# A gated layer in seven-product block form: a new order of the products, and output by adding stores onto a copy of x

## What was changed

The product M6 (weight set 6, operand set 5) moves from the seventh place to the fourth, so the seventh product is now M5; the banks, the waits, the exchange of the operand sets and the order of VectorE's work follow it. The load of set 5 is issued first instead of last, and the operand sums `BUILD` stand at earlier steps for the second token half. VectorE's products of the context are taken out of `epilogue` into a function of their own.

In the last pass x is no longer loaded. GpSimd copies x from `xq` to `out` in DRAM during the gate and up quads (16 copies of 1 MB), and the last pass adds the gated tile to `out` with a store with `accum_op=ADD` from GpSimd's queue, one of 1 MB for each quad (two of 512 KB for the last). VectorE writes the gated product straight into the accumulator's tile. The accumulator's tiles rotate over three buffers instead of two, the third one being the former buffer of x.

```diff
 
-STEPS = [(0, 3, 0, True), (1, 4, 1, True), (2, 2, 2, True), (3, 1, 0, False),
-         (4, 0, 1, False), (5, 6, 2, False), (6, 5, 3, True)]
-
-BUILT = {0: 2, 1: 4, 2: 6, 5: 8, 6: 10}
-
-WSUMS = [(2, 0, 3, False), (3, 0, 1, False), (4, 2, 3, False), (5, 1, 3, True), (6, 2, 0, True)]
+STEPS = [(0, 3, 0, True), (1, 4, 1, True), (2, 2, 2, True), (6, 5, 3, True),
+         (3, 1, 0, False), (4, 0, 1, False), (5, 6, 2, False)]
+STEP_OF = {w: s for s, (w, _b, _r, _f) in enumerate(STEPS)}
+
+BUILT = {0: 2, 1: 4, 2: 6, 3: 8, 6: 10}
+
+WSUMS = [(2, 0, 3, False), (6, 2, 0, True), (3, 0, 1, False), (4, 2, 3, False), (5, 1, 3, True)]
...
@@ -296,12 +297,16 @@
         FINAL = (12, 21, 11, 22)
         fin = lambda n: n - 2 * (J_D + 24)
 
+        def pb(n):
+
+            return prev[n % 2] if part(n) < 3 else (xl[:], prev[0], prev[1])[fin(n) % 3]
+
         def wait_prev(e, n, p):
 
             if part(n) < 3:
                 e.wait_ge(s_pl[n % 2].h, 16 * PREV_LOADS[n])
             else:
-                e.wait_ge(s_pt[n % 2][PLACE[p] // 2].h, 16 * (fin(n) // 2 + 1))
+                e.wait_ge(s_pt[fin(n) % 3][PLACE[p] // 2].h, 16 * (fin(n) // 3 + 1))
 
         blk = gctx.enter_context(nc.Block("main"))
 
...
             def load_acc(n):
-                if part(n - 2) < 3:
-                    e.wait_ge(s_pst[n % 2].h, 16 * PREV_STORES[n - 2])
                 if part(n) < 3:
+                    if part(n - 2) < 3:
+                        e.wait_ge(s_pst[n % 2].h, 16 * PREV_STORES[n - 2])
                     e.dma_start(prev[n % 2], acc_d[n % 16]).then_inc(s_pl[n % 2].h, 16)
                     return
+                i = fin(n)
+                if i == 0:
+                    for b in range(2):
+                        e.wait_ge(s_ss[b].h, 16 * 8)
+                elif i <= 2:
+                    e.wait_ge(s_pst[i - 1].h, 16 * PREV_STORES[2 * J_D + 46 + i - 1])
+                else:
+                    e.wait_ge(s_po[i % 3].h, 16 * (i // 3))
                 for g in range(2):
-                    if part(n - 2) == 3:
-                        e.wait_ge(s_po[n % 2][g].h, 16 * (fin(n - 2) // 2 + 1))
                     c = slice(g * 1024, g * 1024 + 1024)
-                    e.dma_start(prev[n % 2][:, c], acc_d[n % 16][:, c]).then_inc(s_pt[n % 2][g].h, 16)
+                    e.dma_start(pb(n)[:, c], acc_d[n % 16][:, c]).then_inc(s_pt[i % 3][g].h, 16)
 
             def load_fin(n, g):
                 c = slice(g * 1024, g * 1024 + 1024)
                 if fin(n) >= 1:
                     e.wait_ge(s_fo.h, 4 * (fin(n) - 1) + 2 * g + 2)
-                elif g == 0:
-                    for i in range(2):
-                        e.wait_ge(s_ss[i].h, 16 * 8)
-                e.dma_start(xl[:, c], xq_d[fin(n)][:, c]).then_inc(s_fl[g].h, 16)
                 e.dma_start(sl[:, c], s_d[fin(n)][:, c]).then_inc(s_fl[g].h, 16)
-
-            def store_out(n, g):
-                c = slice(g * 1024, g * 1024 + 1024)
-                e.wait_ge(s_fo.h, 4 * fin(n) + 2 * g + 2)
-                e.dma_start(out_d[fin(n)][:, c], prev[n % 2][:, c]).then_inc(s_po[n % 2][g].h, 16)
-
-            def store_last(n, t):
-                c = slice(t * 512, t * 512 + 512)
-                e.wait_ge(s_fo.h, 4 * fin(n) + t + 1)
-                e.dma_start(out_d[fin(n)][:, c], prev[n % 2][:, c]).then_inc(s_po[n % 2][t // 2].h, 16)
 
             def load_b(f, h):
 
@@ -427,7 +424,7 @@
                     src = lambda c, half: (z_d if f == 1 else ctx_d)[h, c, half]
                 else:
                     src = lambda c, half: y_d[h, c][:, (f - 3) * 8192 + half * 4096:(f - 3) * 8192 + (half + 1) * 4096]
-                for b, half, c, step in ((1, 1, 1, 3), (0, 0, 0, 4), (6, 1, 0, 5), (5, 0, 1, 6)):
+                for b, half, c, step in ((5, 0, 1, 3), (1, 1, 1, 4), (0, 0, 0, 5), (6, 1, 0, 6)):
                     e.wait_ge(s_mm.h, 7 * last + step + 1)
                     e.dma_start(b5d[:, b, h].rearrange("p k t -> p (k t)"), src(c, half)).then_inc(s_bl[(b, h)].h, 16)
...
@@ -462,8 +459,6 @@
                 if kind(n) == "d" and part(n) == 3:
                     for g in range(2):
                         load_fin(n, g)
-                        if fin(n) >= 1:
-                            store_out(n - 1, g)
                 if n + 1 < NQ and kind(n + 1) == "d" and part(n + 1) >= 1:
                     load_acc(n + 1)
                 store_z(n, 1)
@@ -493,11 +488,8 @@
                 elif n % 4 == 3:
                     load_raw(nxt + 1, 1)
                     load_wd(nxt + 2, 0)
-            for t in range(4):
-                store_last(NQ - 1, t)
-            for i in range(2):
-                for g in range(2):
-                    e.wait_ge(s_po[i][g].h, 16 * (9 if i == (NQ - 1) % 2 else 8))
+            for i in range(3):
+                e.wait_ge(s_po[i].h, 16 * (7 if i == 0 else 5))
 
         @blk.gpsimd
...
                 for w, a, b, sub in WSUMS:
                     if j >= 2 and u == 0:
-                        e.wait_ge(s_mm.h, 7 * last_quad(j - 2) + w + 1)
+                        e.wait_ge(s_mm.h, 7 * last_quad(j - 2) + STEP_OF[w] + 1)
...
@@ -519,13 +511,26 @@
 
                 e.dma_start(wdb_d[i // 2, i % 2], wd_d[i // 2, i % 2]).then_inc(s_wdc.h, 16)
 
+            def copy_x(i):
+
+                e.dma_start(out_d[i], xq_d[i]).then_inc(s_xc.h, 16)
+
+            def add_out(n, g):
+                if n < 0 or kind(n) != "d" or part(n) < 3:
+                    return
+                if fin(n) == 0:
+                    e.wait_ge(s_xc.h, 16 * 16)
+                e.wait_ge(s_fo.h, 4 * fin(n) + (2 if g == 0 else 4))
+                c = slice(0, 2048) if g is None else slice(g * 1024, g * 1024 + 1024)
+                e.dma_start(out_d[fin(n)][:, c], pb(n)[:, c], accum_op=ALU.add).then_inc(s_po[fin(n) % 3].h, 16)
+
             def accumulate(n):
                 if n < 0 or kind(n) != "d" or part(n) == 0:
                     return
                 for p, src, done_ in ((11, qb, s_c11), (22, vr, s_c22)):
                     wait_prev(e, n, p)
                     e.wait_ge(done_.h, n + 1)
-                    dst = prev[n % 2][:, at(p)]
+                    dst = pb(n)[:, at(p)]
                     s_pa.inc(e.tensor_tensor(dst, dst, src[n % 2], op=ALU.add))
 
             def sums0(m):
@@ -583,14 +588,20 @@
                 scaled(n)
                 if 2 * J_UG <= n < 2 * J_WO and n % 2 == 1:
                     cast_wd((n - 2 * J_UG) // 2)
+                    if n % 8 == 1:
+                        copy_x((n - 2 * J_UG) // 8)
                 if n % 4 == 0 and n >= 4:
                     wsum(nxt - 1, 1)
                 elif n % 4 == 2:
                     wsum(nxt, 0)
                 elif n % 4 == 3:
                     wsum(nxt, 1)
+                add_out(n - 1, None)
+                if n % 4 == 3:
                     wsum(nxt + 1, 0)
             accumulate(NQ - 1)
+            add_out(NQ - 1, 0)
+            add_out(NQ - 1, 1)
 
         @blk.tensor
         def _(e):
...
@@ -645,8 +656,8 @@
                             e.wait_ge(s_b0.h, 4 * (h + 1))
                         elif s <= 2:
                             e.wait_ge(s_b2.h, 8 * (h + 1) + s - 2)
-                        elif s >= 5:
-                            e.wait_ge(s_b0e.h, 4 * h + 2 * (s - 4))
+                        elif s in (3, 6):
+                            e.wait_ge(s_b0e.h, 4 * h + (2 if s == 3 else 4))
                     elif n - 2 * h in FIRST_QUAD and s in BUILT:
                         e.wait_ge(s_bb.h, 20 * (FIRST_QUAD[n - 2 * h] - 1) + 10 * h + BUILT[s])
                     if s == 0:
@@ -657,15 +668,15 @@
                     elif s == 2 and n >= 1:
                         e.wait_ge(s_q.h, n)
                         wait_done(e, 12, n - 1)
-                    elif s == 3:
-                        e.wait_ge(s_m3.h, n + 1)
-                    elif s == 4:
-                        e.wait_ge(s_w.h, n + 1)
-                    elif s == 5:
-                        e.wait_ge(s_v.h, n + 1)
-                    elif s == 6 and n >= 1:
+                    elif s == 3 and n >= 1:
                         e.wait_ge(s_r.h, n)
                         wait_done(e, 21, n - 1)
+                    elif s == 4:
+                        e.wait_ge(s_m3.h, n + 1)
+                    elif s == 5:
+                        e.wait_ge(s_w.h, n + 1)
+                    elif s == 6:
+                        e.wait_ge(s_v.h, n + 1)
                     for k in range(8):
                         ins = e.matmul(bank(n, role)[:], wring[j % 2][:, w * 1024 + k * 128:w * 1024 + (k + 1) * 128],
                                        b5d[:, b, h, k, :], start=(first and k == 0), stop=(k == 7),
...
-                    e.wait_ge(s_gm.h, m)
+                    e.wait_ge(s_fo.h, m)
                 et = 2 * (job(n) - (J_D + 24)) + p // 10 - 1
```

(88 more changed lines are left out.)

## The program it belongs to

```python
xn = layernorm(x)
q, k, v = xn @ Wq.T + bq, xn @ Wk.T + bk, xn @ Wv.T + bv
context = (elu(q) + 1) * cumsum((elu(k) + 1) * v, axis=1) * 128 ** -0.5
s = context @ Wo.T + bo
z = fwht(xn * SU_ug) / 64
up, gate = z @ W_up.T * (Wscale_up * 64), z @ W_gate.T * (Wscale_gate * 64)
h = fwht(silu(gate) * up * SU_dp) / 64
g = silu(h @ W_down.T * (Wscale_dp * 64))
return x + s * g
```

## Where the time went without the edit

| | |
|---|---|
| Time, median of 3 runs | 3559.67 us (3547.49 to 4125.63) |
| The profiled execution | 3557.83 us, span of its slowest core 3556.2 us |
| Spans of the eight cores | 3518.4 to 3556.2 us |
| Busy share: PE, DVE, ACT, POOL | 94%, 56%, 36%, 56% |
| Matmuls `ps<-bset,wring` | 14336, 3268.9 us busy |
| Sums of weights on GpSimd `wring<-raw` | 1280, 1743.3 us busy |
| DMA | 582.56 MB, mean 164 GB/s |

### Its profile

One profiled execution on the slowest core, in us unless ns is written; L12 is line 12 of the kernel. 1 busy time (PEld: TensorE's weight loads), 2 busy tenths in 40 slices (PEclk: granted clock), 3 DMA queues, 4 the chain that ended last, 5 costly groups with the idle time before them and its releaser, 6 DMA issues.

```text
span 3556.2 us, 53333 instructions; the slowest of 8 cores (3518.4 to 3556.2 us)
## 1 busy us (share of the span) xinstructions
PE 3355.1 (94%) x15296; PEld 1509.2 (42%) x15296; DVE 2008.7 (56%) x2632; ACT 1264.3 (36%) x2143; POOL 1985.4 (56%) x1535
## 2 busy tenths in 40 slices
PE   3999999989999999999999999999999999999776
PEld 2444344434444444444444444444444444344333
DVE  7787667786444444444444444455363554746766
ACT  6445444433232333333232333333344323222332
POOL 5666445554565545545565555554554666867453
PEclk9999889999999999999999999999999999999988
DMA  7346655553444444443444444354353556657788
GB/s 252 130 140 185 169 168 169 158 197 104 140 126 123 119 131 137 121 131 112 142 125 125 119 131 134 119 163 177 131 190 125 214 203 234 243 207 278 211 239 231
DMA packets 176534, 582.56 MB, mean 164 GB/s; under 512 B 18560, under 2 KB 104832, under 8 KB 131712
## 3 DMA queue, kind: packets, MB, share of 16 engines
q1 hardware_dynamic: 151904, 524.35, 43.5%
q0 software_dynamic: 2048, 33.56, 6.1%
q10 hardware_dynamic: 22304, 21.26, 2.6%
HBM read 465.85 MB, written 180.36 MB: 182 GB/s over the span
## 4 chain that ended last, share of the span: by engine, by line
PE 80%; DMA 8%; DVE 6%; issue 3%; ACT 1%; SPq 1%; POOL 0%; DVEq 0%; ACTq 0%; POOLq 0%
PE ps L670 76%; DMA out<-f 3%; PE ps_s L619 2%; DVE bset L921 2%; DMA raw<-wj 1%; DMA f<-acc 1%; PE ps_s L624 1%; DMA wbf<-wdb 1%; DVE stats L1008 1%; DVE f L982 1%; DVE sl L1000 1%; DMA stg<-x 0%; DVE re L943 0%; DMA bset<-x 0%; PE ps_s L616 0%
## 5 line engine op out<-in xcount | busy, mean ns | idle before, releaser
L670 PE MATMUL ps<-bset,wring 128*128 128x512 bf16 x14336 | 3268.9, 384 | 71.2 <-DVE bset L921 36.5
L514 POOL TENSOR_TENSOR wring<-raw 128x512 bf16<-128x512 f32 x1280 | 1743.3, 1389 | 1266.6 <-PE ps L670 1082.0
L670 PEld LDWEIGHTS ps<-bset,wring 128*128 128x128 bf16 x14336 | 1414.3, 99 | 1819.3 <-issue 227.5
L859 ACT COPY stg<-ps 128x512 f32<-128x512 f32 x256 | 149.5, 584 | 1112.3 <-PE ps L670 1112.2
L1058 DVE TENSOR_TENSOR stg<-ps,stg 128x512 f32<-128x512 f32 x256 | 176.5, 689 | 580.3 <-PE ps L670 571.2
L1067 DVE TENSOR_TENSOR stg<-ps,stg 128x512 f32<-128x512 f32 x256 | 176.9, 691 | 281.1 <-PE ps L670 275.6
L812 ACT CAST wring<-raw 128x512 bf16<-128x512 f32 x512 | 284.5, 621 | 32.6 <-DMA raw<-wj 28.9
L1088 DVE TENSOR_TENSOR stg<-stg,ps 128x512 f32<-128x512 f32 x256 | 174.3, 681 | 139.5 <-PE ps L670 139.4
L529 POOL TENSOR_TENSOR f<-f,stg 128x512 f32<-128x512 f32 x96 | 127.9, 1343 | 212.3 <-DVE stg L1097 95.1
L800 ACT COPY raw<-ps_s 128x512 f32<-128x512 f32 x256 | 149.5, 587 | 269.9 <-PE ps_s L624 249.6
L1105 DVE TENSOR_TENSOR stg<-ps,stg 128x512 f32<-128x512 f32 x240 | 165.1, 688 | 142.0 <-PE ps L670 142.0
(11 more groups left out here) (70 smaller groups left out, 1313.2 us busy)
## 6 DMA issues: line engine op xcount, KB each, us to landing
raw<-wj SPq DMA_DIRECT2D x192, 1024.0 KB, 6.1
acc<-f SPq DMA_DIRECT2D x48, 1024.0 KB, 4.2
wdb<-wd POOLq DMA_DIRECT2D x64, 512.0 KB, 6.5
y<-yst SPq DMA_DIRECT2D x256, 128.0 KB, 2.2
wbf<-wdb SPq DMA_DIRECT2D x64, 512.0 KB, 6.8
bset<-y SPq DMA_DIRECT2D x32, 1024.0 KB, 9.4
f<-acc SPq DMA_DIRECT2D x32, 1024.0 KB, 6.0
z<-zhl SPq DMA_DIRECT2D x64, 256.0 KB, 4.2
```

Of the source, the lines that this page charges most:

```text
L514: s_ws.inc(e.tensor_tensor(wring[j % 2][:, w * 1024 + u * 512:w * 1024 + (u + 1) * 512], raw[u][:, a * 512:(a + 1) * 512], raw[u][:, b * 5 ...
L670: ins = e.matmul(bank(n, role)[:], wring[j % 2][:, w * 1024 + k * 128:w * 1024 + (k + 1) * 128], b5d[:, b, h, k, :], start=(first and k == ...
```

## Timing with the edit

Faster: a run takes 1.2% less time than it did.

The changed kernel took 3512.82 us (median of 4 runs, lowest 3507.17) beside 3557.59 us for the kernel before. The ratio is 0.988 with a 95% interval of 0.9855 to 0.9905, so it is about 1.2% faster. The predicted 3513 us was met, but several terms of its sum were not, as the experiments show.

What follows compares the result with a forecast made beforehand. TensorE was taken to bound the kernel nearly everywhere, except the last pass and the operand-set exchange. Sum: 3559.7 - 27 (output) - 20 (exchange) - 4 (clock) + 4 (last store) = 3513 us, range 3480 to 3548.

Steps and rivals of the forecast that it cites:

- the bound: Nearly the whole kernel: TensorE is the limit, busy all 100 us from 3100 to 3200 us, about 12.9 us a quadrant step.
- 16 MB copy of x: Copy of x to the output in DRAM: runs while TensorE is the limit and costs nothing.
- the last store: End of the kernel: the last adding store lands later than a plain one, a loss of about 4 us.
- the output, 27 us: Last pass over W_down, sixteen steps: surplus of 38 us over TensorE's limit, of which 27 us were taken as gain.
- The buffer's chain: Last pass: store lands after 9.04 us, then the load into the same buffer takes 6.58 us; 15.3 us a step.
- the wait for weight loads behind the stores: Sync queue: weight loads stood behind waits for stores and cost TensorE 25.6 us; the change was to end this.
- the exchange, 20 us: Exchange of operand sets: TensorE waited 36.5 us for sums; loading the first sum's operands first and earlier sums gain 20 us.
- The 4 us for a steadier clock: TensorE's granted clock: it dips less after the change, a gain of 4 us.

## Afterwards

### Why the time came out as predicted, and where the prediction was wrong all the same

**The main cause.** The kernel became 1.2% faster mainly because VectorE's sums of the operand sets for the second token half are now done before TensorE wants them. Before, the last four of them ran inside the quad that used them, and TensorE waited 33 to 38 us by core for sums; now it waits about 10 us. With only these sums moved, and the old order of products, loads and output, quads 192 to 240 took 634.2 us instead of 650.2 (632.5 with the full change) and the whole kernel had a ratio of 0.9892 (0.9796 to 0.9987) to the kernel before, beside 0.988 for the full change. The output part alone had a ratio of 0.9984, which is no measurable gain, and the new order alone (with its earlier sums) 0.9923. By stages, as medians over the cores, the change won 30 us at the exchanges of operand sets up to quad 240 and 28 us in the last pass, and lost 23 us in the stage of k, v and q and 3 us at the end.

**Right: the bound.** The forecast took TensorE as the limit nearly everywhere and the change as acting where it stands idle. From quad 56 to 176 nothing changed (1503.4 and 1502.2 us), and the 16 MB copy of x within it was free.

**Right: the last store.** About 4 us were set against the adding store at the end; the end behind the start of the last quad went from 30.0 to 33.1 us.

**Wrong in size: the output, 27 us.** The forecast timed the last pass by the chain of a store's landing and the load behind it, 15.3 us a quad near the end, against 12.9 us in which TensorE is the limit. The quads of that pass took 17.4 us each before (260.8 us for fifteen), so there was more to win, yet the output part won less. Alone it brought 11.9 us in the last pass and cost 2.9 us behind it, 9 us in all; on top of the new order also 9 us (242.3 to 232.5 us, and 32.2 to 33.1 us). The buffer's chain was rightly named: with two buffers instead of three the changed kernel lost 30 us. So was the wait for weight loads behind the stores: in the last pass it fell from 19.8 to 3.2 us with the output alone. What was left out is a new wait that took its place, TensorE's for ScalarE's casts of weights, none before and 27.2 us with the output alone (22.1 us with the full change). VectorE's gating product, 0.69 us long as a rule, lasts 10.1 to 10.7 us at three quads while GpSimd runs on, and ScalarE's casts and TensorE wait behind it. A single wait on GpSimd that gives VectorE its turn took the last pass from 232.5 to 220.3 us and the end from 33.1 to 35.4 us, so this ate about 10 us of the gain. Why the product is kept out there is open: with plain stores GpSimd ran up to nineteen operations on end beside such products and none took over 1.8 us. Also left out is that a load of the accumulator lands later beside the adding stores, after a median of 10.6 us in the last 200 us of the changed kernel where it took 6.3 us before.

**Wrong in its mechanism, and too small: the exchange, 20 us.** The prediction said that the first sum had to wait for the set loaded last, and that the new order of loads cured it. At quads 178, 194, 210 and 226 the waits were for the last sums, not the first, and moving the sums alone cured them. Only at quad 48, the first exchange, did the new order bring what the moved sums did not, about 3 us. The gain was also larger: 6.7 us at quads 48 to 56, 5.9 us at 176 to 180 and 17.7 us at 192 to 240, some 30 us even before the last pass.

**Missed: the cost of the new order.** With M6 fourth, the tiles 12, 21 and 11 are ready one step later and tile 22 right behind tile 21, so three of the four come together at the quad's end. In the stage of k, v and q, where each tile passes back and forth between ScalarE and VectorE, this cost 23 us (670.5 to 693.6 us). Nothing in the forecast's sum answers to it. That the new order brings it is shown, since the moved sums alone and the output alone left the stage at 669 us; that the late tiles are the reason is read from the traces, where TensorE waited 29.7 us in this stage before and 49.0 us after, most of the increase for ScalarE's casts and VectorE's side work. Putting ScalarE's and VectorE's work back at its old places made it worse, 713.8 us.

**Missed: what the new order brings in the last pass.** It took 242.3 us with the new order and 256.2 us with only the sums moved, with the old output in both (260.8 us before). TensorE's waits there fell from 48.0 to 35.3 us with the new order and to 40.2 us with the sums, spread over weight loads, operand sums and side matmuls. Which of them starts it is open.

**The sum, and luck in it.** The forecast took off 47 us net. The span of the median core in one trace each went from 3528.8 to 3496.4 us, 32 us less, and that agrees with the stages. The slowest core's median time fell by 45 us, so the predicted 3513 us was met. The difference lies in how far the slowest core stood behind the median one, 27 us in the trace before and 15 us in the trace after: before, its stage of k, v and q took 696.2 us where the median core took 670.5 us, and in later measurements the kernel before took 3546.58 and 3543.79 us, not 3557.59 us. The 32 us, too, are a balance of errors: the missed loss of 23 us and the overrated output (27 us against 9 us) were offset by exchanges that gave more and by a last pass that the new order shortened. So the number was met partly by luck. The 4 us for a steadier clock can't be told apart: the mean granted clock of the cores rose from 0.976 to 0.986 before to 0.983 to 0.988 after.

### What to carry to other kernels

When one engine waits for another's preparatory work, look at the stretch in which the wait falls and at where that work stands in the other engine's program before changing the order of the main computation: here eight sums moved to earlier places brought as much as the whole change (ratios of 0.9892 and 0.988). A reordering that lets results come later can be paid for where results are passed on between engines (23 us here), even if it helps elsewhere, so price it stage by stage. When an output is moved to GpSimd's queue, look in the new trace at the longest, not only the median, duration of VectorE's operations with two operands in SBUF: here three of 64 products of 0.69 us took over 10 us and cost about as much as the output's whole net gain.

### What the runs showed of the hardware

VectorE's product of two bf16 tiles in SBUF (0.69 us) was kept out by GpSimd for the length of seven operations, 10.1 us in the changed kernel, and for up to ten, 12.0 us, with the output alone. It ended 0.57 us behind the last of them; with one pause in GpSimd's program it took 4.31 us and ended 0.56 us behind the operation before the pause. The Trainium skill, "SBUF — State Buffer", section "Who interferes with whom", says that a VectorE instruction with two SBUF inputs contends with a GpSimd instruction that reads SBUF, and that this contention is an exclusive lock; the trace agrees, and adds that the loser can be passed over for several instructions in a row. It isn't always so: other gating products beside GpSimd's sums in the changed kernel took 1.0 to 1.8 us, GpSimd's five sums took 7.09 us instead of 6.38 in the kernel with the pause, and with the new order and plain stores nineteen GpSimd operations on end kept no such instruction over 1.8 us. What decides between the two cases was not tried.

A copy of 1 MB from DRAM to DRAM, sixteen times beside streaming weights, cost nothing that the stage shows (1503.4 us without and 1502.2 us with it), and an adding store of 1 MB on GpSimd's queue landed after a median of 12.3 us in the last 200 us of the changed kernel (9.4 us in the kernel with two buffers, whose two busiest queues took 67% of the DMA engines' time there, beside 77%):

```profile
out<-f POOLq DMA_DIRECT2D x9, 1024.0 KB, 12.3
```
